# Odd row chunks issued from ScalarE's own DMA queue instead of SyncE's, in a graph layer on eight cores

## The edit

ScalarE issues the chunks with odd numbers itself. It issues the first three (1, 3 and 5) at its start, and each later one right behind its sum of the chunk six earlier, once that sum is complete. SP keeps the even chunks, and all other loads and the stores.

```diff
+        def rows_of(n):
+
+            tile, first, width = CHUNKS[n]
+            return adj_rows[tile, first // CHUNK, :, first % CHUNK:first % CHUNK + width]
...
         @block.sync
...
             for n, (tile, first, width) in enumerate(CHUNKS):
-                if n >= CHUNK_SLOTS:
-
-                    before = n - CHUNK_SLOTS
-                    sp.wait_ge(act_summed if before % 2 else dve_summed, before // 2 + 1)
-                sp.dma_start(chunk[n % CHUNK_SLOTS][:, 0:width],
-                             adj_rows[tile, first // CHUNK, :, first % CHUNK:first % CHUNK + width]).then_inc(
-                                 chunk_in[n % CHUNK_SLOTS], 16)
+                if n % 2 == 0:
+                    if n >= CHUNK_SLOTS:
+
+                        sp.wait_ge(dve_summed, (n - CHUNK_SLOTS) // 2 + 1)
+                    sp.dma_start(chunk[n % CHUNK_SLOTS][:, 0:width], rows_of(n)).then_inc(
+                        chunk_in[n % CHUNK_SLOTS], 16)
...
         @block.scalar
         def _(act):
+            def load_chunk(n):
+
+                act.dma_start(chunk[n % CHUNK_SLOTS][:, 0:CHUNKS[n][2]], rows_of(n)).then_inc(
+                    chunk_in[n % CHUNK_SLOTS], 16)
+
+            for n in range(1, CHUNK_SLOTS, 2):
+                load_chunk(n)
+
             def sum_chunks(tile, which):
...
                     nc.scalar.activation(rows, rows, ACT.Copy,
                                          accum_out=parts[:, tile, i:i + 1]).then_inc(act_summed, 1)
+                    if n + CHUNK_SLOTS < len(CHUNKS):
+
+                        act.wait_ge(act_summed, n // 2 + 1)
+                        load_chunk(n + CHUNK_SLOTS)
```

## What the kernel has to compute

```python
# x: 8192 x 256, adj: 8192 x 8192, W: 256 x 256, b: 256, all f32
h = jnp.maximum(_layernorm(x, axis=-1), 0.0)
adj_hat = adj + jnp.eye(adj.shape[0], dtype=adj.dtype)
d = 1.0 / jnp.sqrt(adj_hat.sum(axis=1))
norm_adj = d[:, None] * adj_hat * d[None, :]
return x + (norm_adj @ h) @ W.T + b
```

## The kernel as it stood

| | us |
|---|---|
| median of 3 runs (lowest, highest) | 844.73 (844.14, 846.77) |
| the profiled execution's own time | 844.71 |
| its span on the slowest core, and range over the cores | 842.5 (837.8 to 842.5) |
| PE busy | 360.3 (43%) |
| DVE busy | 336.5 (40%) |
| ACT busy | 258.6 (31%) |
| POOL busy | 321.5 (38%) |
| DMA queue q1 | 278.15 MB, 97.7% of 16 engines |
| share of DMA in the chain that ended last | 86% |

### One profiled run, no edit

One profiled execution on the slowest core, in us unless ns is written; L12 is line 12 of the kernel. 1 busy time (PEld: TensorE's weight loads), 2 busy tenths in 40 slices (PEclk: granted clock), 3 DMA queues, 4 the chain that ended last, 5 costly groups with the idle time before them and its releaser, 6 DMA issues.

```text
span 842.5 us, 2989 instructions; the slowest of 8 cores (837.8 to 842.5 us)
## 1 busy us (share of the span) xinstructions
PE 360.3 (43%) x618; PEld 155.8 (18%) x618; DVE 336.5 (40%) x477; ACT 258.6 (31%) x296; POOL 321.5 (38%) x403
## 2 busy tenths in 40 slices
PE   0252252344324322524344354435343345788646
PEld 0110021111111110211111111112111112233435
DVE  3234235234244333444335333334443354443544
ACT  1323223322232232233223333323332234433422
POOL 6453553542634374475642244134233322120000
PEclk9966766566765867667866675666766666899978
DMA  8999999999999999999999999999999999999993
GB/s 276 337 338 340 341 342 338 336 340 337 335 340 336 340 336 326 342 341 341 336 338 340 341 338 333 338 338 338 336 337 338 339 340 331 334 336 332 332 330 128
DMA packets 39332, 278.34 MB, mean 330 GB/s; under 512 B 4369, under 2 KB 4754, under 8 KB 5778
## 3 DMA queue, kind: packets, MB, share of 16 engines
q1 hardware_dynamic: 39314, 278.15, 97.7%
HBM read 277.09 MB, written 1.05 MB: 330 GB/s over the span
## 4 chain that ended last, share of the span: by engine, by line
DMA 86%; ACT 5%; issue 4%; DVE 2%; POOL 2%; PE 1%; SPq 0%; DVEq 0%; POOLq 0%
DMA chunk<-adj_rows 86%; ACT chunk L335 5%; DVE parts L400 1%; PE banks L522 1%; POOL lane_sums L299 1%; POOL lane_sums L298 1%; PE banks L509 0%; DVE x_own L453 0%; POOL h_own L283 0%; SPq L225 0%; POOL root L323 0%; DVE newton_row L407 0%; POOL rstd L257 0%; DVE stats L387 0%; DVE scale L422 0%
## 5 line engine op out<-in xcount | busy, mean ns | idle before, releaser
L463 PE MATMUL banks<-t_tiles,dh 128*128 128x512 f32 x416 | 297.4, 881 | 451.0 <-ACT dh L367 451.0
L400 DVE TENSOR_REDUCE parts<-chunk 128x1 f32<-128x2048 f32 (+1 forms) x114 | 256.3, 2248 | 265.1 <-DMA chunk<-adj_rows 264.8
L335 ACT ACTIVATE chunk<-chunk 128x2048 f32<-128x2048 f32 (+1 forms) x113 | 213.8, 1892 | 445.2 <-DMA chunk<-adj_rows 445.2
L463 PEld LDWEIGHTS banks<-t_tiles,dh 128*128 128x128 f32 x416 | 115.2, 291 | 632.0 <-issue 632.0
L323 POOL TENSOR_TENSOR root<-total,minus_half 128x1 f32<-128x1 f32 x56 | 31.1, 556 | 326.6 <-DVE total L446 326.3
L446 DVE TENSOR_REDUCE total<-parts 128x1 f32<-128x5 f32 (+1 forms) x56 | 8.8, 158 | 155.7 <-ACT chunk L335 155.6
L298 POOL TENSOR_TENSOR lane_sums<-lane_sums,t_tiles 128x1024 f32<-128x1024 f32 x28 | 65.6, 2344 | 6.1 <-DMA t_tiles<-adj_cols 5.4
L299 POOL TENSOR_TENSOR lane_sums<-lane_sums,t_tiles 128x1024 f32<-128x1024 f32 x28 | 65.7, 2345 | 2.2
L283 POOL TENSOR_SCALAR x_ring<-x_ring,meanvar 128x256 f32<-128x256 f32 x56 | 63.8, 1149 | 2.9
L278 POOL TENSOR_SCALAR var_eps<-meanvar 128x2 f32<-128x2 f32 x32 | 7.3, 230 | 149.1 <-DVE meanvar L391 148.9
L367 ACT ACTIVATE dh<-x_ring,scale 128x256 f32<-128x256 f32 x52 | 26.4, 508 | 121.5 <-DVE scale L422 121.5
(11 more groups left out here) (47 smaller groups left out, 109.4 us busy)
## 6 DMA issues: line engine op xcount, KB each, us to landing
chunk<-adj_rows SPq DMA_DIRECT2D x222, 1024.0 KB, 19.7
t_tiles<-adj_cols SPq DMA_DIRECT2D x28, 1024.0 KB, 20.3
x_ring<-x_rows SPq DMA_DIRECT2D x7, 1024.0 KB, 22.7
t_own<-adj_cols SPq DMA_DIRECT2D x4, 1024.0 KB, 22.3
chunk<-adj_rows SPq DMA_DIRECT2D x3, 512.0 KB, 13.2
x_own<-x_rows SPq DMA_DIRECT2D x1, 1024.0 KB, 26.1
out_rows<-x_own SPq DMA_DIRECT2D x3, 256.0 KB, 2.6
chunk<-adj_rows SPq DMA_DIRECT2D x1, 384.0 KB, 8.6
```

The source lines that it names most:

```text
L335: nc.scalar.activation(rows, rows, ACT.Copy, accum_out=parts[:, tile, i:i + 1]).then_inc(act_summed, 1)
L400: nc.vector.tensor_reduce(parts[:, tile, i:i + 1], chunk[n % CHUNK_SLOTS][:, 0:WIDTHS[tile][i]], AX, ALU.add).then_inc(dve_summed, 1)
L463: last = nc.tensor.matmul(m_ps[:, IH * f + k, :], features[:, P * f:P * f + P], t_of(tile)[:, BANK * k:BANK * k + BANK], start=start, stop ...
```

## On the chip

Slower: a run takes 0.71% more time than it did.

The changed kernel takes 851.03 us (median of 4 runs, 850.21 to 852.24) where the kernel before takes 845.06 us (median of 4 runs, the three of the table above and one more): 1.0071 times as long, 95% interval 1.0056 to 1.0085. That is 6.0 us more. On the mean of the eight cores the profiled span went from 840.6 to 845.3 us.

What follows compares the result with a forecast made beforehand. The prediction took DMA transfers to bound the kernel: 844.7 us less 0.7 at the start and 1.5 at the end gives 842.5 us, range 836 to 850.

Steps and rivals of the forecast that it cites:

- The middle: From about 100 to 700 us: the DMA engines are full with the waits in place, so the change frees nothing.
- The start: First 10 us, at a DMA share of 0.80: a second engine issuing chunks should save about 0.7 us.
- The end: After 820 us, where SP issues the last two chunks late: last tile but one ready about 1.5 us sooner.
- the rival: Full-rate rows: two queues share engines less well, or even chunks come late; 1% loss, about 851 us; slower by over 0.3%: 0.23.

## Afterwards

### Why the prediction was wrong

**The middle was called safe, and it is where the time went.** The prediction was 842.5 us, with a range of 836 to 850; the kernel took 851.03 us. The prediction said that in the middle the change frees nothing and, by a sum with no term for it, costs nothing, because the DMA engines are full and six chunks stay the limit. The engines are full only while enough transfers are under way. With one queue the chunks land in the order in which the tile totals need them, and both engines sum each as it lands. With two, ScalarE's chunks run ahead and lie landed in their slots: it waited for a chunk 24 times, not 109, and 501 us in all for the tile's scale, not 121.5 us. GpSimd, with two pairs of column tiles to add, is late with some roots in both kernels, and VectorE then starts no sum for some 10 us. With one queue the DMA share stayed at 0.99 through such a wait. With two, only even chunks and column tiles were still under way: on core 3 ScalarE's queue moved nothing from 380 to 385 us and the share fell to 0.64, and on another core, 60 us earlier, to 0.45.

**The main cause is these dry spells between 300 and 420 us.** There the changed kernel falls 4.1 us of transfer time behind (bytes not yet moved, at 338 GB/s), out of 5.9 us at 800 us. With GpSimd's roots made ahead of its adding of column tiles, the dips are gone and the kernel is 1.0028 times the kernel before, not 1.0071 (1.0061 in a second measurement); the same edit does nothing for the kernel before (0.9998). With the change undone in tiles 14 to 27 alone, whose time holds the dips, they are gone too and the ratio is 1.0025. The kernel before with four chunk slots in place of six has dips in the same stretch on one queue (323 and 328 GB/s in two slices), though no clear loss of time (1.0010). 1.0071 less 1.0028 is 0.0043, or 3.6 us of 845; with the second measurement it is 0.0033, or 2.8 us. The two dipping slices of the first one add up to 3.6 us: of 40 equal slices of 21.2 us, the mean of the cores falls from 338 to 314 GB/s in the 16th and from 338 to 304 in the 19th, which is 1.5 and 2.1 us.

**The rest is open.** Some 2.1 to 2.4 us (0.0025 to 0.0028 of 845) stay with the dips removed. With the roots early in both kernels, the changed one is 2.2 us of transfers behind at 800 us, and only 0.3 us of it comes from 300 to 420 us; it builds up little by little. Two queues that share the engines a little less well would do that, and so would many small shortages. In the first pair of kernels the traces lean to the former: from 100 to 300 and 420 to 800 us the mean DMA share is 0.995 in both, while the mean rate is 337.5 GB/s before and 336.7 GB/s after, which is 1.4 us. So this part is not idle time; but a difference of 0.25% is small, and no run settles it. The Trainium skill, in DMA: Bandwidth & Descriptors, Queues, rings and completion order, says that every DMA engine serves the queues that have work in turn, packet by packet. The trace agrees: from 370 to 375 us the two queues of core 3 took 49.7% and 49.6% of the engines' time, and an odd chunk, with less ahead of it on its queue, lands 14.8 us after its issue, an even one 19.6 us.

**The start gained nothing.** The prediction gave 0.7 us for the second issuer. ScalarE does issue its three chunks from 0.73 to 2.10 us, side by side with SP, but at 20 us the cores had moved the same bytes as before (shortage 0.0 us). What comes first changed for the worse: VectorE's first statistics began at 10.61 us, where they had begun at 6.48 us (10.6 to 12.0 us on the eight cores, from 6.1 to 8.0 us). The Trainium skill, in DMA: Bandwidth & Descriptors, Issuing engines are not separate DMA queues, says that issuing from several engines saves only the sequencer's time, and the trace agrees: not even that was worth anything here.

**The end gained what was forecast, and it did not show.** The prediction said that SP's last issues, held behind ScalarE's sum, starve the DMA engines, and that lifting this would bring 1.5 us. The windows of the changed kernel at the end:

```profile
820.00:825.00 5.00, 3.23 (x13) 2.45 (x11) 2.29 (x1) 2.00 (x2) 0.00 (x0) 0.90 1.02 339
825.00:830.00 5.00, 0.00 (x0) 0.00 (x0) 3.20 (x5) 2.00 (x2) 0.55 (x1) 0.78 1.00 304
830.00:835.00 5.00, 4.77 (x12) 3.88 (x13) 2.12 (x2) 1.15 (x2) 0.00 (x0) 0.54 0.52 186
```

The share stays at 1.00 to 830 us (core 3), where it had been 0.84 and 0.39 from 820 to 830 us (core 2, then the slowest). Part of that is only that core 3 runs 5 us later. Counted back from each core's last total, the mean share from 12 to 9, 9 to 6 and 6 to 3 us before it was 0.94, 0.76 and 0.38, and is 0.98, 0.96 and 0.48: the gain is real. At 815 us the cores are 6.0 us of transfers behind; their last totals are 4.4 us later and their spans 4.7 us longer. So some 1.3 to 1.6 us were won back after a loss that was already there.

**The size of the rival.** The prediction's strongest way to the other side named odd chunks that run ahead while the even ones come late, and gave 851 us. Its mechanism was in good part the one that the runs showed. The time came out there by luck: that price was a round 1% on the full-rate stretches, while the loss measured is not spread over them, and most of it is in two spells.

### What to carry to other kernels

A DMA share of 1.00 says that enough transfers are under way, not how many could be missed. Before loads are moved to a second queue, look at who frees each slot and what else that engine waits for: chunks that have landed behind a consumer that is blocked are no reserve of transfers, and the order of one queue had kept the engines fed through the same late roots. When transfers bound a kernel, take the longest wait in the chain that frees the buffers (here total, root, scale) and compare it with the transfer time still under way at that moment.

### What the runs showed of the hardware

In the changed kernel the share was back before the rate: from 390 to 395 us the eight cores moved 306 GB/s on average at a share of 0.99, where the kernel before moved 345 GB/s at 1.00. Of the 4.1 us of transfers lost between 300 and 420 us, about 2.4 us are idle DMA time and the rest such windows, and with the roots early both are gone (0.3 us in all). Why the rate is low there is open: a single core of the kernel before also had 283 GB/s at a share of 0.98 from 330 to 335 us, with no dry spell before it. The kernel before took 845.06, 834.54 and 839.09 us in three sets of runs, the last two on different chips, a spread of 1.3%, about twice the effect under study; only ratios within one set could be compared.
